# Eight-core macaron transformer kernel: one GELU step for chain 0, fewer filler matmuls, z(0) and bias rows on ScalarE, down products in another order

## What was changed

Chain 0's GELU after the output projection is one instruction of 256 tokens instead of two of 128, and raises its semaphore by two at once. In the first stage, z(0) is computed by ScalarE as scale times x plus a shift (a new small VectorE operation gives the shift, and the denominator goes ahead of `below`), and is turned before the ternary weights; the bias rows are made by two ScalarE operations and one of VectorE in place of three of GpSimd; the squares of both chains are summed in two matmul steps with one VectorE add fewer. The down products wait for each GELU by itself, and in the first stage their order against the squares is changed. Fillers: 14 to 12 at the start, 6 to 0 before the squares, 8 to 3 before the layers, 9 to 5 and 4 to 0 in the last stage. In the last stage z_lo(1) goes ahead of add_low(0).

```diff
 def one_sum(F, c):
-    return F.first or c == 0
+    return not F.first and c == 0
 def none_at(layer):
...
+    OuterFfn.shift = sem("ffn_shift")
...
     def prepare_ternary(w):
         ps = (m.ps_h[1], m.ps_vo[0])[w]
-        if w == 0:
-            pe.wait_ge(s.ident_loaded, DMA)
         pe.wait_ge(s.ternary, w + 1)
         for c in range(FC):
             last = pe.transpose(ps[:, c * P:(c + 1) * P], m.tern[:, w, c * P:(c + 1) * P], m.ident[:, :])
...
     def turn(F, c):
+        if F.first and c == 0:
+            pe.wait_ge(s.ident_loaded, DMA)
         pe.wait_ge(F.z[c], F.n)
         transposes(pe, m.ps_k[c][:, K_COLS], lambda j: m.fz[c][:, j, :], m).then_inc(F.turned_z[c], 1)
...
     def outer_down(F, c, j):
-        if j == 0:
-            pe.wait_ge(F.gelu[c], FC * F.n)
-            if F.first:
-                pe.wait_ge(s.down_kept, 1)
-                if c == 1:
-
-                    pe.wait_ge(s.par_kept, 1)
+        if j == 0 and F.first:
+            pe.wait_ge(s.down_kept, 1)
+            if c == 1:
+
+                pe.wait_ge(s.par_kept, 1)
         for k in range(FC):
+            if j == 0:
+                pe.wait_ge(F.gelu[c], FC * (F.n - 1) + k + 1)
             last = pe.matmul(m.ps_vo[c][:, j * P:(j + 1) * P], m.h[c][:, k, j * P:(j + 1) * P], m.downT[:, k, :],
                              start=k == 0, stop=k == FC - 1)
         last.then_inc(F.down[c], 1)
...
     def squares(F, c):
         if one_sum(F, c):
-            pe.wait_ge(F.hsum[c], 4 * F.n)
+            pe.wait_ge(F.hsum[c], 3 * (F.n - 1) + 4)
             for j in range(BLK):
                 last = pe.matmul(m.ps_k[c][:, j:j + 1], m.hss[c][:, 0, half(j)], m.ones[:, 0:1], start=True, stop=True)
         else:
             for i in range(2):
-                pe.wait_ge(F.hsum[c], 4 * (F.n - 1) + i + 2)
+                pe.wait_ge(F.hsum[c], 3 * (F.n - 1) + i + 2)
                 for j in range(BLK):
                     last = pe.matmul(m.ps_k[c][:, j:j + 1], m.hss[c][:, i, half(j)], m.ones[:, 0:1],
                                      start=i == 0 and j == 0, stop=i == 1 and j == 1, skip_group_check=True)
         last.then_inc(F.ssq[c], 1)
     ones_set()
-    keep_warm(m.ps_h[0], 1, 14)
+    keep_warm(m.ps_h[0], 1, 12)
     prepare_total(0)
     keep_warm(m.ps_h[0], 1, 8)
+    turn(fin, 0)
     prepare_ternary(0)
     prepare_total(1)
-    turn(fin, 0)
     keep_warm(m.ps_h[0], 1, 2)
     outer_up(fin, 0)
     keep_warm(m.ps_k[0], 0, 4)
...
     prepare_ternary(1)
     prepare_par()
     outer_up(fin, 1)
-    keep_warm(m.ps_k[0], 0, 6)
+    outer_down(fin, 0, 0)
     squares(fin, 0)
-    outer_down(fin, 0, 0)
     outer_down(fin, 0, 1)
+    outer_down(fin, 1, 0)
     squares(fin, 1)
-    outer_down(fin, 1, 0)
     outer_down(fin, 1, 1)
-    keep_warm(m.ps_h[0], 1, 8)
+    keep_warm(m.ps_h[0], 1, 3)
     for l in range(LAYERS):
         if l == 0:
             turn_z2(-1, 0)
...
     back_x1_half(7, 1, 1)
     keep_warm(m.ps_vo[0], 0, 1)
     back_x(8, 0)
-    keep_warm(m.ps_vo[0], 0, 9)
+    keep_warm(m.ps_vo[0], 0, 5)
     turn_z2(7, 1)
     keep_warm(m.ps_vo[0], 0, 1)
     back_x_half(1, 0)
...
     turn(fout, 0)
     keep_warm(m.ps_vo[0], 0, 3)
     outer_up(fout, 0)
-    keep_warm(m.ps_vo[1], 0, 4)
     turn(fout, 1)
     outer_down(fout, 0, 0)
     outer_up(fout, 1)
...
         act.wait_ge(s.ternary_turned, 1)
         act.activation(m.upT[:, :, :].rearrange("p c d -> p (c d)"), m.ps_h[1][:, 0:FF], ACT.Copy).then_inc(s.up_kept, 1)
+    def normal(F, c):
+
+        act.wait_ge(F.shift, 1)
+        for j in range(BLK):
+            last = act.activation(m.fz[c][:, j, :], m.x_tm[c][:, j, :], ACT.Identity, bias=m.scale[c][:, SHIFT, j:j + 1],
+                                  scale=m.scale[c][:, ALPHA, j:j + 1])
+        last.then_inc(F.z[c], 1)
+
+    def bias_rows():
+
+        rows = slice(0, LO_ROW + LAYERS)
+        act.wait_ge(s.bias_loaded, 8 * DMA)
+        act.activation(m.bias_in[rows, ROW_K:ROW_Q + 1, :], m.bias_in[rows, ROW_K:ROW_Q + 1, :], ACT.Copy,
+                       bias=1.0).then_inc(s.bias_steps, 1)
+        act.wait_ge(s.bias_steps, 1)
+        act.activation(m.bias[:, :, :], m.bias_in[:, :, :], ACT.Copy).then_inc(s.bias_steps, 1)
+
     def exp_k(l, c):
         if none_at(l):
...
         act.wait_ge(s.log_den[c], l + 1)
         act.activation(m.rec[c][:, :], m.rec[c][:, :], ACT.Exp, bias=m.ln_eps[:, 0:1], scale=-1.0).then_inc(s.recip[c], 1)
-    def gelu_o(l, c):
+    def gelu_o_whole(l, c):
         if none_at(l):
             return
         load_tables(GELU_TANH)
         act.wait_ge(s.proj_o[c], l + 1)
-        act.activation(m.g[0][c][:, :], m.ps_h[c][:, SEQ:2 * SEQ], ACT.Gelu_apprx_tanh).then_inc(s.gelu_o[c], 1)
+        act.activation(m.g[0][c][:, :], m.ps_h[c][:, SEQ:2 * SEQ], ACT.Gelu_apprx_tanh).then_inc(s.gelu_o[c], BLK)
     def gelu_o_half(l, c, j):
         if none_at(l):
...
     load_tables(GELU)
     abs_sums(0)
     abs_sums(1)
+    normal(fin, 0)
+    z_hi(fin, 0)
     keep_up()
-    z_hi(fin, 0)
     gelu(fin, 0, 0)
     gelu(fin, 0, 1)
     z_hi(fin, 1)
...
         gelu(fin, 1, k)
     square(fin, 1)
     ln_eps()
+    bias_rows()
     for l in range(LAYERS):
         if l == 0:
             enter_full(0)
...
         recip(l, 0)
         exp_q(l, 1)
         exp_k(l, 1)
-        for j in range(BLK):
-            gelu_o_half(l, 0, j)
+        gelu_o_whole(l, 0)
         log_den(l, 1)
         recip(l, 1)
         for j in range(BLK):
...
         dve.wait_ge(F.alpha[c], 2 * F.n - 1)
         dve.reciprocal(sc[:, ALPHA, :], sc[:, DEN, :]).then_inc(F.alpha[c], 1)
+    def shift(F, c):
+
+        sc = m.scale[c]
+        dve.wait_ge(F.alpha[c], 2 * F.n)
+        dve.scalar_tensor_tensor(sc[:, SHIFT, :], m.fmv[c][:, :, 0], -1.0, sc[:, ALPHA, :], ALU.mult,
+                                 ALU.mult).then_inc(F.shift, 1)
+
+    def bias_low_rows():
+
+        lo_rows = slice(LO_ROW, LO_ROW + LAYERS)
+        dve.wait_ge(s.bias_steps, 2)
+        dve.tensor_tensor(m.bias[lo_rows, :, :], m.bias_in[lo_rows, :, :], m.bias[lo_rows, :, :].bitcast(F32),
+                          ALU.subtract).then_inc(s.bias_ready, 1)
+
     def outer_z(F, c):
         dve.wait_ge(F.alpha[c], 2 * F.n)
...
         dve.tensor_tensor(m.hsq[c][:, 0:2, :], m.h[c][:, 0:2, :], m.h[c][:, 0:2, :], ALU.mult).then_inc(F.hsum[c], 1)
     def add_low(F, c):
-        dve.wait_ge(F.hsum[c], 4 * F.n - 3)
+        dve.wait_ge(F.hsum[c], 3 * (F.n - 1) + 1)
         dve.tensor_tensor(m.hss[c][:, 0, :], m.hsq[c][:, 0, :], m.hsq[c][:, 1, :], ALU.add).then_inc(F.hsum[c], 1)
     def add_high(F, c):
...
             return
         for k in (2, 3):
             dve.wait_ge(F.hsq[c], 2 * (F.n - 1) + k - 1)
-            dve.wait_ge(F.hsum[c], 4 * (F.n - 1) + k)
+            dve.wait_ge(F.hsum[c], 3 * (F.n - 1) + k)
             dve.tensor_tensor(m.hss[c][:, 3 - k, :], m.hss[c][:, k - 2, :], m.hsq[c][:, k, :], ALU.add).then_inc(F.hsum[c], 1)
     def mean_square(F, c):
...
     outer_stats(fin, 0)
     outer_means(fin, 0)
     thresholds(0)
+    denominator(fin, 0)
     below(0)
-    denominator(fin, 0)
+    alpha(fin, 0)
+    shift(fin, 0)
     ternary(0)
-    alpha(fin, 0)
-    outer_z(fin, 0)
     outer_stats(fin, 1)
     outer_means(fin, 1)
     z_lo(fin, 0)
...
     enter_stats(0)
     enter_means(0)
     mean_square(fin, 1)
+    bias_low_rows()
     enter_z(0)
     beta(fin, 1)
     outer_residual(fin, 1)
...
     alpha(fout, 1)
     outer_z(fout, 1)
     square_low(fout, 0)
+    z_lo(fout, 1)
     add_low(fout, 0)
-    z_lo(fout, 1)
     add_high(fout, 0)
     square_low(fout, 1)
     mean_square(fout, 0)
...
         pool.tensor_tensor(m.sel[:, :], m.ident[:, 0:LAYERS], m.ident[:, LO_ROW:LO_ROW + LAYERS],
                            ALU.add).then_inc(s.sel_ready, 1)
-    def bias_rows():
-
-        rows, lo_rows = slice(0, LO_ROW + LAYERS), slice(LO_ROW, LO_ROW + LAYERS)
-        pool.wait_ge(s.bias_loaded, 8 * DMA)
-        pool.tensor_scalar(m.bias_in[rows, ROW_K:ROW_Q + 1, :], m.bias_in[rows, ROW_K:ROW_Q + 1, :], 1.0, 1.0,
-                           ALU.add, ALU.mult).then_inc(s.bias_steps, 1)
-        pool.wait_ge(s.bias_steps, 1)
-        pool.tensor_copy(m.bias[:, :, :], m.bias_in[:, :, :]).then_inc(s.bias_steps, 1)
-        pool.wait_ge(s.bias_steps, 2)
-        pool.tensor_tensor(m.bias[lo_rows, :, :], m.bias_in[lo_rows, :, :], m.bias[lo_rows, :, :].bitcast(F32),
-                           ALU.subtract).then_inc(s.bias_ready, 1)
-        pool.wait_ge(s.bias_ready, 1)
-
     def rstd(l, c, i):
         if none_at(l):
...
     sd(fin, 1)
     eps_records()
     selectors()
-    bias_rows()
     rms(fin, 0)
     enter_rstd(0)
     rms(fin, 1)
```

## The computation

```python
def _ternary_linear(x, w):
    alpha = jnp.mean(jnp.abs(w))
    w_t = jnp.sign(w) * (jnp.abs(w) > 0.5 * alpha)
    rms = jnp.sqrt(jnp.sum(x * x, axis=-1, keepdims=True)) / jnp.sqrt(d)
    return jnp.einsum('bsd,fd->bsf', x / (rms + EPS), w_t)

def outer(x):                        # 128 -> 512 -> 128
    h = gelu_exact(_ternary_linear(x, w_up))
    return _ternary_linear(h, w_down)

def blocks(x):                       # 8 of them
    Q, K = elu(x @ Wq + bq) + 1, elu(x @ Wk + bk) + 1
    value = x @ Wv + bv
    KV, Ksum = sum_n(K * value), sum_n(K)
    V = Q * KV / (Q * Ksum + 1e-6)
    x = ln(gelu_tanh(V @ Wo + bo) + x) * ln1_s + ln1_b
    x = ln(gelu_tanh(gelu_tanh(x @ W1 + b1) @ W2 + b2) + x) * ln2_s + ln2_b

x = x + 0.5 * outer(layernorm(x))
x = x + blocks(layernorm(x))
x = x + 0.5 * outer(layernorm(x))
```

## The kernel as it stood

| what | value |
|---|---|
| time, median of 3 runs | 196.83 us (196.77 to 197.24) |
| the profiled execution: its time, its span | 196.37 us, 194.4 us |
| granted TensorE clock in the profiled execution | 0.996 to 1.000 over the cores |
| busy share TensorE, VectorE, ScalarE, GpSimd | 93%, 73%, 71%, 29% |
| chain that ended last: by engine | PE 44%, ACT 28%, DVE 17%, issue 5%, POOL 4% |
| chain 0's normalised x starts to be turned for layer 0 | 23.90 us |
| GpSimd at the bias rows in the first stage (three instructions) | 11.97 to 14.92 us |
| ones matmuls of the line of `keep_warm`, writing ps_k and ps_h | 27.0 and 11.4 us busy |

### One profiled run, no edit

One profiled execution on the slowest core, in us unless ns is written; L12 is line 12 of the kernel. 1 busy time (PEld: TensorE's weight loads), 2 busy tenths in 40 slices (PEclk: granted clock), 3 DMA queues, 4 the chain that ended last, 5 costly groups with the idle time before them and its releaser, 6 DMA issues.

```text
span 194.4 us, 3930 instructions; the slowest of 8 cores (193.4 to 194.4 us)
## 1 busy us (share of the span) xinstructions
PE 181.0 (93%) x1275; PEld 159.8 (82%) x1275; DVE 142.1 (73%) x566; ACT 138.1 (71%) x287; POOL 57.3 (29%) x127
## 2 busy tenths in 40 slices
PE   7988999999999999999999999999999999999892
PEld 7978978897888779878987798788878878798792
DVE  0589788659865986598569766976697679757773
ACT  2348069769966996799579948995898589856360
POOL 3282233213321332133223322332332233223311
PEclk9999999999999999999999999999999999999999
DMA  5366777540000000000000000000000000000001
GB/s 127 106 171 194 211 206 195 166 121 0 3 2 0 0 3 0 0 0 5 0 0 0 5 0 0 5 0 0 0 3 0 0 2 3 0 0 3 0 0 56
DMA packets 12195, 7.72 MB, mean 40 GB/s; under 512 B 1032, under 2 KB 11024, under 8 KB 12176
## 3 DMA queue, kind: packets, MB, share of 16 engines
q1 hardware_dynamic: 11504, 6.95, 12.7%
q10 hardware_dynamic: 672, 0.52, 1.1%
HBM read 7.21 MB, written 0.26 MB: 38 GB/s over the span
## 4 chain that ended last, share of the span: by engine, by line
PE 44%; ACT 28%; DVE 17%; issue 5%; POOL 4%; POOLq 0%; DVEq 0%; ACTq 0%
PE ps_h L566 10%; ACT L773 10%; PE ps_vo L591 7%; ACT rec L830 5%; PE ps_h L421 4%; ACT rec L841 4%; PE ps_vo L602 4%; PE ps_h L552 3%; POOL rstd L1495 3%; PE ps_vo L651 3%; PE ps_h L513 2%; PE ps_k L602 2%; ACT x_fm L889 2%; ACT g L855 2%; PE ps_vo L421 2%
## 5 line engine op out<-in xcount | busy, mean ns | idle before, releaser
L773 ACT ACT_TABLE_LOAD x34 | 43.6, 1283 | 2.4 <-issue 1.8
L1495 POOL TENSOR_TENSOR rstd<-mv,minus_half 128x1 f32<-128x1 f32 x48 | 25.7, 548 | 53.3 <-DVE mv L1137 53.3
L864 ACT ACTIVATE h<-ps_h,par 128x256 f32<-128x256 f32 x64 | 26.8, 470 | 7.9 <-PE ps_h L566 3.9
L421 PE MATMUL ps_k<-ones 128*128 128x128 f32 x212 | 27.0, 277 | 0.0
L421 PEld LDWEIGHTS ps_k<-ones 128*128 128x128 f32 x212 | 25.1, 192 | 0.0
L566 PE MATMUL ps_h<-x_fm,w 128*128 128x256 f32 x96 | 23.4, 380 | 0.0
L1144 DVE TENSOR_SCALAR z<-y,mv,rstd 128x128 f32<-128x128 f32 x48 | 16.5, 344 | 4.4 <-POOL rstd L1495 3.0
L566 PEld LDWEIGHTS ps_h<-x_fm,w 128*128 128x128 f32 x96 | 17.0, 191 | 1.6
L591 PE MATMUL ps_vo<-w,h 128*128 128x128 f32 x128 | 17.1, 277 | 0.0
L591 PEld LDWEIGHTS ps_vo<-w,h 128*128 128x128 f32 x128 | 16.0, 195 | 1.3 <-issue 1.3
L1129 DVE BATCH_NORM_STATS2 st<-y 128x6 f32<-128x128 f32 x48 | 14.1, 294 | 0.8
(11 more groups left out here) (163 smaller groups left out, 434.2 us busy)
## 6 DMA issues: line engine op xcount, KB each, us to landing
w<-in_W SPq DMA_DIRECT2D x16, 256.0 KB, 3.1
qkv<-in_Wk SPq DMA_DIRECT2D x8, 64.0 KB, 2.8
qkv<-in_Wq SPq DMA_DIRECT2D x8, 64.0 KB, 2.5
qkv<-in_Wv SPq DMA_DIRECT2D x8, 64.0 KB, 2.6
wo<-in_Wo SPq DMA_DIRECT2D x8, 64.0 KB, 2.0
raw_tern<-in_w_up ACTq DMA_DIRECT2D x1, 256.0 KB, 4.1
x_tm<-in_x SPq DMA_DIRECT2D x2, 128.0 KB, 4.5
raw_tern<-in_w_down ACTq DMA_DIRECT2D x1, 256.0 KB, 5.3
```

The costliest lines, as they stand in the source:

```text
L421: pe.matmul(ps[:, 2 * SEQ * bank:2 * SEQ * bank + P], m.ones[:, 0:P], m.ones[:, 0:P], start=True, stop=True)
L773: act.preload_act_table_set(name)
L864: act.activation(m.h[c][:, k, :], m.ps_h[c][:, k * SEQ:(k + 1) * SEQ], ACT.Gelu_apprx_tanh, bias=m.par[:, col:col + 1]).then_inc(s.gelu_h[ ...
L1495: pool.tensor_tensor(m.rstd[i][c][:, j:j + 1], m.mv[i][c][:, j, 1:2], m.minus_half[:, 0:1], ALU.pow).then_inc((s.rstd1, s.rstd2)[i][c], 1)
```

## Expected

The prediction took TensorE's own order to set the first stage's pace. First stage 2.5, layers 0.1 and last stage 0.4 sum to 3.0 us saved, so 193.8 us, 192.6 to 195.4 eight times in ten.

## Measured

Change in run time: -1.5%.

The changed kernel takes 193.94 us (median, 193.5 to 194.55) against 196.83 before; the ratio is 0.9849 with a 95% interval of 0.9812 to 0.9886. Single runs of 208 us or more (here one of before, at 209.62 us, and one each of two later kernels, at 211.35 and 208.95) are slow runs and left out of every comparison.

The account below looks back on a forecast made before the run.

Parts of the forecast that it names:

- The forecast for the whole first stage: First stage: TensorE's own order sets the pace; it shrinks in four terms and more, together 2.5 us, for both chains.
- Fillers at the start: Start of the first stage: two fillers fewer, at 0.11 us an instruction, are worth 0.4 us.
- z(0) off VectorE: First stage: z(0) leaving VectorE frees 0.6 us and adds a shift of about 0.2, so 0.4 us gained.
- Fillers at the end of the first stage: Before layer 0: last fillers fall from 16 instructions to 6, the turn can follow z at once, 0.9 us gained.
- Bias rows off GpSimd: First stage: without them on GpSimd, z(1) gains 0.4 us and the first squaring about as much, 0.8 together.
- charge 0.5 us to the new operation: First stage: low bias rows, on VectorE ahead of enter_z(0), take back the 0.5 us from adds and down products.
- The two saved adds and the down products ahead of the squares: First stage: two adds fewer and down products that start before the squares should give 0.5 us more.
- The layers: Eight layers: one GELU step gains 0.05 us a layer where the reciprocal ends last, loses it elsewhere; 0.1 us gained.
- The last stage: Last stage: 8 filler instructions, 1.05 us, go but only a third counts; the rest gives 0.1; 0.4 us gained.
- The way to the other side: First stage: fewer fillers drop TensorE to some 0.21 us an instruction, costing 5.4 us, 199.2; slower by over 0.3%: 0.04.

## Afterwards

### Why the prediction was right, and where it was not

The forecast was 193.8 us, measured 193.94. The main cause of the gain is the first stage. From VectorE's operation for the thresholds of the ternary weights to the turn (the first matmul that transposes chain 0's z for layer 0) it takes 14.75 us instead of 16.59. Two parts of the change make it: with the fillers cut alone the turn came at 15.49, with the work moved alone at 15.97. Taken in steps, the time says the same. All the moved work and the single GELU step, with every filler of before, took 194.82 us, 1.8 less than the kernel before in the same session (196.65); the traces put some 0.7 of it in the first stage, 0.7 in the layers and 0.2 in the last stage. With the first stage's fillers cut as well it took 193.39, another 1.4 less. With the last stage's fillers cut too, which is the whole change, it took 193.94. The order matters: cut alone, without the moved work, the fillers made the kernel slower, 198.06 us, because TensorE's clock fell to half on six of the eight cores of the trace.

The forecast for the whole first stage was 2.5 us; chain 0's x for layer 0 came at 22.28 us instead of 24.32 on the core compared, 2.04 sooner. The terms one by one:

- **Fillers at the start, 0.4 us.** The thresholds came at 6.91 us instead of 7.31 on the core compared. Over all eight cores the mean moved only from 6.79 to 6.69, because the opening's pace differs from core to core and from run to run. The gain stands on the cores with the slowest opening, which bear on the slowest core's time: there 28 filler instructions take 5.99 or 6.06 us and 24 take 5.49.
- **z(0) off VectorE, 0.4 us.** Not tried by itself. In the traces VectorE comes to z(1) 4.56 us after the thresholds instead of 4.81, but chain 0's first up product starts 3.71 us after them instead of 3.27: ScalarE takes 0.89 us for z(0) where VectorE took 0.60, and copies the up weights behind the rounding of the turned z(0), so that they are ready 3.57 us after the thresholds instead of 2.95.
- **Fillers at the end of the first stage, 0.9 us.** Right in kind. With all fillers of before in the changed kernel the turn came 1.22 us later, 15.97 against 14.75: 0.6 because z itself starts later (the six fillers ahead of the down products, which the prediction left out), 0.6 because the last fillers hold the turn, which needs only z's first half. Of this 0.4 is given back, 0.2 as the turn then waits for z's second half and 0.2 by the GELU behind W2 in layer 0. So the 0.8 us kept agree with the forecast in size, but by terms that it did not have.
- **Bias rows off GpSimd, 0.8 us.** This step failed. The slow-downs were read rightly: z(1) fell from 1.00 to 0.60 us and the first squaring of h from 1.06 to 0.68. But with the bias rows put back on GpSimd, the squares' matmul came only 0.35 us later, and the turn 0.16 us sooner. What the move gained it gave back at the new place: VectorE's operation on the low rows runs beside GpSimd's power, which z and so the turn wait for, and that takes 1.23 us instead of 0.69. With the operation left out (the low rows then hold what ScalarE copied) the power took 0.69 us again and the turn came 0.5 us earlier. The prediction did charge 0.5 us to the new operation, but as its own time on VectorE; with that charge the move was still to bring 0.3 us, and it cost 0.16. The two saved adds and the down products ahead of the squares, 0.5 us more in the forecast, were not tried by themselves. The page "SBUF — State Buffer" of the Trainium skill, section "Who interferes with whom", says that a VectorE instruction with two SBUF inputs and a GpSimd instruction that reads SBUF exclude each other for the whole of the one that starts first; the trace comes close to that, as the low rows start at 19.61 us, the power at 19.63, and the power ends at 20.86, 0.57 us after the low rows, where it takes 0.69 by itself.
- **The layers, 0.1 us.** Measured 0.56 on the core compared and 0.69 to 0.78 on the seven others. The single GELU step does what was foreseen, 0.05 us off the table load's start, but in every layer and not in some: with two steps again the period was 18.94 to 18.98 us, with one 18.88 to 18.92, some 0.4 us in all. Another 0.36 us is a stall that was not foreseen. In layer 1 before, VectorE's residual of chain 1 starts 0.74 us after its GELU instead of 0.38, on all cores, with nothing in the trace that it waits for:

```profile
54.42 0.45 ACT L855 ACTIVATE g<-ps_h 128x128 f32<-128x128 f32 x2
```

```profile
55.16 0.29 DVE L1122 TENSOR_TENSOR y<-ps_h,g 128x128 f32<-128x128 f32 x1 [0.96 <-ACT g L855]
```

  After, a stall of this size stands in layer 3 ahead of a small operation, and costs 0.05 us. Its place goes with VectorE's own stream: with the fillers cut alone it stands where it stood before, and the kernel with the moved work alone has it where the changed kernel has it. Its cause was not tried.
- **The last stage, 0.4 us.** The undisturbed cores gained exactly this, 19.56 to 19.14 us from the GELU behind W2 of layer 7 to the end, but only half of it by the fillers: with these put back it is 19.34. The slowest core, which sets the time, lost 0.6: its clock fell to 0.50 for over 3 us. With these fillers put back no core had such a fall in four runs, and the kernel took 193.39 us, 0.55 less by the medians, though the intervals of the two ratios overlap. So by the medians this part of the change costs more than it brings.
- **The way to the other side.** A fall of TensorE to the slow pace of its opening, in the first stage, was named, with 199.2 us. With the fillers cut alone such a fall happened by the clock, close to 7 us at half clock on one core of the trace (196.1 us, the slowest), and the time was 198.06. In the changed kernel the down product of chain 0 stands ahead of the squares and starts 0.47 us after the second up product, where with the fillers cut alone TensorE idled 1.97 us, and no core lost the clock there. That the last stage has the same risk was not seen.

That the total came so close is luck in part, because errors cancel: the moved bias rows and the last stage brought less than forecast, the layers more.

### What to carry to other kernels

Before a filler is cut, look at what TensorE does in the microseconds that it covered: cut where real products can move up at once, and keep it where the engine would stand idle, even if an undisturbed core would gain. When work moves to another engine, price what it runs beside at its new place as well as what it leaves. With eight cores, read each stage on all of them, since the slowest one may be slow for a reason that the mean doesn't show.

### What the runs showed of the hardware

- The granted clock falls from 1.00 to 0.50, nothing between, and stays down for 3 to 7 us although TensorE is then fully busy. What TensorE did before: in the first stage, with the fillers cut alone, it idled 1.97 us; in the last stage of the changed kernel it was busy 2.44 us of the 4 before the fall. The page "TensorE: Matmul & The Clock Gate", section "What's actually happening", of the Trainium skill names the same two levels, 1.2 and 2.4 GHz; the trace agrees.
- The same activity doesn't bring the same clock: all eight cores idled those 1.96 to 1.99 us and one lost the clock; all eight were busy 2.44 or 2.45 of those 4 us and one lost it. With the last fillers back they were busy 3.08 or 3.09, and no core fell in four runs. By a mean clock of 0.991 or less for a run, a fall came on one core in three of four runs of the changed kernel, on one to four cores in each of four runs with the GELU in two steps, and on three to seven in each of nine runs with the fillers cut alone.
- The opening fillers go at 0.19 to 0.23 us an instruction (4.66 and 5.49 us over 24, 5.99 over 28), nearly twice what later ones take (1.95 over 16), while the granted clock of that stretch reads 1.00: the clock row doesn't show the slow pace of the opening. Together with the arrival of the weights, for whose sum TensorE waited on two of the eight cores, it spreads the thresholds over 1 us between the cores.
- VectorE has stalls of 0.2 to 0.37 us at fixed places of its instruction stream, the same on all cores of a kernel. One of them was worth 0.36 us, about as much as the GELU step that the change was partly about.
- A GpSimd power of 128x2 takes 0.69 us alone and 1.23 beside a VectorE operation of only 8 partitions that reads two tiles.
